# GpSimd instead of VectorE multiplies the weight units by the reciprocals of their block scales, in the attention stage of a two-layer kernel

## What was changed

For 59 of the 68 weight units (8 to 66) VectorE stops after the reciprocals, and GpSimd multiplies the unit by them in place, ahead of its scaling of the unit before. ScalarE then waits for GpSimd's semaphore. The first eight units, the last one, and all units of activations stay with VectorE. The number of operations is unchanged.

```diff
+    def by_pool(i):
+        return NPRE <= i < NWA - 1
+
+    def pool_norms(i):
+        return sum(1 for k in range(i + 1) if by_pool(k))
...
     def act_program(e):
         def unit_big(i):
-            e.wait_ge(sm("u_norm"), i + 1)
+            if by_pool(i):
+                e.wait_ge(sm("u_pnorm"), pool_norms(i))
+            else:
+                e.wait_ge(sm("u_norm"), i + 1 - pool_norms(i))
...
             e.wait_ge(sm("q_step"), step[0])
+            if by_pool(i):
+                e.reciprocal(out=uam[r][:, 0:nb], in_=usc[r][:, 0:nb]).then_inc(sm("u_inv"), 1)
+                return
             inc(e.reciprocal(out=uam[r][:, 0:nb], in_=usc[r][:, 0:nb]))
...
+        def unit_divide(i):
+            r, nb = i % R, width(i) // 16
+            e.wait_ge(sm("u_inv"), pool_norms(i))
+            part = blocks(ubuf[r][:, 0:width(i)], 16)
+            e.tensor_tensor(out=part, in0=part, in1=each16(uam[r], nb), op=ALU.mult).then_inc(sm("u_pnorm"), 1)
+
         def unit_scale(i):
...
+            if i + 1 < NU and by_pool(i + 1):
+                unit_divide(i + 1)
             unit_scale(i)
```

## The computation

```python
def fp4_quant_dequant(x):              # blocks of 16 along the last axis
    xb = x.reshape(shape[:-1] + (shape[-1] // BLOCK, BLOCK))
    scale = jnp.max(jnp.abs(xb), axis=-1, keepdims=True) / 6.0
    scale = jnp.maximum(scale, jnp.float32(1e-12))
    xn = xb / scale
    idx = jnp.searchsorted(_MID, jnp.abs(xn))
    q = _GRID[idx] * jnp.sign(xn) * scale
    return q.reshape(shape)

# layer 0
xn = _layernorm(x)
s = attn(xn, Wq, Wk, We, Wr, Wc, Wo)   # projections, l2norm per head, low rank, Wo
gate = fp4_linear(xn, w_gate)          # both operands through fp4_quant_dequant
h = _silu(gate) * fp4_linear(xn, w_up)
x = x + s * _silu(fp4_linear(h, w_down))
# layer 1: a gated recurrence, then 8 experts of which each token takes 2
x = x + hgrn(_layernorm(x)) * _silu(experts(_layernorm(x)))
```

## Baseline

| what | before |
|---|---|
| time, median of 3 (range), us | 1735.87 (1732.02 to 1817.21) |
| time of the profiled execution, us | 1725.23 |
| its span on the slowest core (core 5), us | 1723.7 |
| spans of the 8 cores, us | 1688.4 to 1723.7 |
| granted TensorE clock, mean of a core | 0.870 to 0.882 |
| VectorE busy over the span, us | 1227.3 (71%) |
| TensorE busy over the span, us | 1200.3 (70%) |
| ScalarE busy over the span, us | 838.3 (49%) |
| GpSimd busy over the span, us | 446.7 (26%) |

### Its profile

The page is one execution under the profiler, slowest core; times in us unless marked ns, Lnnn a source line. Parts: engine busy times, 40 slices in busy tenths (PEclk is TensorE's granted clock), DMA queues, the critical chain, the costliest instruction groups (busy, mean ns, idle before and its releaser), DMA issues.

```text
span 1723.7 us, 22939 instructions; the slowest of 8 cores (1688.4 to 1723.7 us)
## 1 busy us (share of the span) xinstructions
PE 1200.3 (70%) x5828; PEld 549.6 (32%) x5828; DVE 1227.3 (71%) x1646; ACT 838.3 (49%) x1762; POOL 446.7 (26%) x354
## 2 busy tenths in 40 slices
PE   1045566456453476999999999964376998988866
PEld 1022233222121232444444444422133443333322
DVE  6679898988675387588888888727475443436985
ACT  2157667767463122254545545434254444436653
POOL 2212222222122022234344343332800000002432
PEclk9987787687776797999999999977588999999988
DMA  9767887789897289488979998899964554555968
GB/s 190 170 142 162 177 182 180 173 189 189 175 181 190 72 141 145 96 153 168 193 180 203 190 188 181 162 206 317 321 213 105 160 160 126 142 159 203 278 139 228
DMA packets 341058, 307.20 MB, mean 178 GB/s; under 512 B 270124, under 2 KB 277180, under 8 KB 339588
## 3 DMA queue, kind: packets, MB, share of 16 engines
q1 hardware_dynamic: 308548, 187.23, 47.3%
q0 software_dynamic: 19696, 93.36, 26.0%
q10 hardware_dynamic: 12688, 25.17, 4.3%
HBM read 195.68 MB, written 106.17 MB: 175 GB/s over the span
## 4 chain that ended last, share of the span: by engine, by line
PE 31%; DVE 25%; issue 15%; DMA 10%; ACT 8%; SPq 6%; another core or an unknown queue 2%; DVEq 1%; POOL 1%; ACTq 1%; POOLq 0%
PE pp L1684 8%; PE pp L1538 5%; DVE uam L990 5%; PE pp L1540 5%; PE pp L1635 4%; PE pp L1469 4%; DVE ubuf L1005 4%; PE pp L1559 3%; ACT qn_bf L650 3%; SPq L523 3%; DVE uam L996 2%; DMA ubuf<-wg_nat 2%; DMA ubuf<-wd_nat 2%; DVE ci L1103 2%
## 5 line engine op out<-in xcount | busy, mean ns | idle before, releaser
L1310 POOL TENSOR_TENSOR ubig<-ubig,usc 128x1024 bf16<-128x1024 bf16 (+1 forms) x136 | 251.3, 1850 | 711.8 <-DVE ubig L1008 711.8
L1538 PE MATMUL pp<-wgT,xqT 128*128 128x512 bf16 (+1 forms) x816 | 292.5, 366 | 51.5 <-DVE ubuf L985 26.7
L1540 PE MATMUL pp<-wuT,xqT 128*128 128x512 bf16 (+1 forms) x816 | 291.4, 366 | 0.0
L577 ACT ACTIVATE ubig<-ubuf 128x1024 bf16<-128x1024 f32 (+1 forms) x136 | 142.8, 1050 | 270.3 <-DVE ubuf L998 216.9
L1466 PE MATMUL pp<-bias,sel 65*128 65x512 bf16 x102 | 46.0, 451 | 268.1 <-ACT qn_bf L650 164.2
L990 DVE TENSOR_REDUCE uam<-ubuf 128x64 f32<-128x1024 f32 (+1 forms) x136 | 157.8, 1160 | 81.2 <-DMA ubuf<-wd_nat 26.4
L1559 PE MATMUL pp<-wdT,hqT 128*128 128x512 bf16 x748 | 177.5, 392 | 25.0 <-DMA wdT<-wdq_d 16.3
L998 DVE TENSOR_TENSOR ubuf<-ubuf,uam 128x1024 f32<-128x1024 f32 (+1 forms) x136 | 164.7, 1211 | 14.9 <-DVE uam L996 0.9
L1008 DVE SCALAR_TENSOR_TENSOR ubig<-ubig,ubuf 128x1024 bf16<-128x1024 bf16 (+1 forms) x136 | 164.6, 1210 | 14.5 <-DVE ubuf L1005 0.5
L1005 DVE SCALAR_TENSOR_TENSOR ubuf<-ubig,ubuf 128x1024 f32<-128x1024 bf16 (+1 forms) x136 | 162.2, 1193 | 4.7 <-ACT ubig L577 4.7
L1103 DVE SCALAR_TENSOR_TENSOR ci<-rawi,conv_i_sb,ci 128x512 f32<-128x512 f32 (+1 forms) x120 | 80.4, 670 | 109.1 <-ACT ci L793 80.2
(11 more groups left out here) (221 smaller groups left out, 2026.0 us busy)
## 6 DMA issues: line engine op xcount, KB each, us to landing
ys_d<-ysh ACTq DMA_DIRECT2D x78, 256.0 KB, 3.4
xbuf<-xin SPq DMA_DIRECT2D x34, 512.0 KB, 5.8
weE_d<-WeE POOLq DMA_DIRECT2D x32, 512.0 KB, 8.3
wec<-weE_d POOLq DMA_DIRECT2D x8, 2048.0 KB
wim<-wifg_d SPq DMA_DIRECT2D x48, 256.0 KB
ubuf<-wg_nat SPq DMA_DIRECT2D x22, 512.0 KB, 4.4
ubuf<-wu_nat SPq DMA_DIRECT2D x22, 512.0 KB, 4.0
xs_d<-wgT SPq DMA_DIRECT2D x13, 768.0 KB, 5.4
```

Source lines behind the costliest of these rows:

```text
L577: e.activation(out=ubig[i % R][:, 0:width(i)], in_=ubuf[i % R][:, 0:width(i)], func=AF.Abs, scale=BIGK).then_inc(sm("u_big"), 1)
L1310: e.tensor_tensor(out=out, in0=out, in1=each16(usc[r], nb), op=ALU.mult).then_inc(sm("u_full"), 1)
L1538: e.matmul(pp[2 * (s % 3)][:, 0:n], lhs, wgT[:, IFF * k + o:IFF * k + o + n], start=(k == 0), stop=(k == KC - 1))
L1540: ins = e.matmul(pp[2 * (s % 3) + 1][:, 0:n], lhs, wuT[:, IFF * k + o:IFF * k + o + n], start=(k == 0), stop=(k == KC - 1))
```

## Forecast, written ahead of the run

The prediction took each attention tile to be bound by a dependency loop through ScalarE's fixed order, not by busy engines. Later hand-overs cost 29 us, less a quarter for the last tiles: +22 us, 1758 us, within 1728 to 1785.

## Timing with the edit

Run time went up by 1.8%.

| what | before | after |
|---|---|---|
| median of the runs, us | 1732.12 (6 runs, 1722.36 to 1817.21) | 1752.28 (6 runs, 1745.94 to 1839.63) |
| ratio to before, 95% interval | 1 | 1.0175 (1.0117 to 1.0233) |
| time of the profiled execution, us | 1725.23 | 1749.61 |
| its span, core 5, us | 1723.7 | 1748.0 |

By its ratio the kernel became 30 us slower (0.0175 x 1732; the interval goes from 20 to 40 us), which is more than the difference of the medians.

A forecast was written before the change was run, and what follows sets the result against it.

The forecast's parts named there:

- a tile is a ring: Attention stage: one tile's normalization of q to the next's, 23.2 us, through ScalarE's fixed order, with the moved 1.24 us multiply inside.
- GpSimd's multiply of 128x1024 would take 2.5 to 2.9 us: Moved f32 multiply on GpSimd: estimated at twice the undisturbed best of a 128x512 one, 2.5 us, up to 2.9.
- ScalarE would get each unit 1.4 us later: Hand-over of each moved unit to ScalarE: about 1.4 us later, hand-over included.
- a second one in its ring: Tiles whose first unit arrives late behind a load: a second moved unit counts, partly hidden; about 2 us in 8 tiles.
- a three-unit tile would lose 1.4 us and a four-unit tile 2, 29 us in all: Attention tiles: 1.4 us lost in some 9 tiles and about 2 us in 8, 29 us in all.
- the change takes 1.24 us per unit off VectorE: VectorE in the attention stage: 1.24 us less per unit, about 4.3 us per tile, 59 units in 17 tiles.
- a quarter of the loss would be absorbed in the last tiles: Last tiles of the attention stage wait for loads and stores: a quarter taken off 29 us, leaving +22 us.
- The rival that VectorE's relief would win out: VectorE's back-to-back work sets the tiles: up to 73 us off, half giving 1700 us; faster by over 2%: chance 0.05.
- The way to the other side: GpSimd's multiply beside VectorE's rounding takes 3 us or more, both units in each ring: 54 us, 1790 us; chance 0.23.

## Afterwards

### Why the prediction was right, and where it was not

The main cause of the loss is that each weight unit reaches ScalarE later inside the loop that carries one tile to the next: 3.0 us after VectorE's reciprocals and not 1.5. With the multiply left out and two memsets in its place on GpSimd, which read nothing but made ScalarE wait until 3.2 us after the reciprocals, a tile with three units and one with four took 55.6 us together, against 51.1 before and 55.0 in the changed kernel. The kernel then took 1.0145 times the time of before, where the change took 1.0175. With only the 34 units moved that ScalarE takes ahead of the normalization of q, they took 54.8 us; with only the other 25, 51.2, and the time was that of before (ratio 0.9996, 0.9944 to 1.0047). VectorE's two rounding operations, which GpSimd's multiply holds up, took away the relief that was to set against this.

The steps of the prediction:

- That a tile is a ring through ScalarE's fixed order, and that the multiply lies in it: right, and shown by that split of the units. VectorE was busy 91 us in 100 and yet not what set the tiles: with the 59 multiplies gone, 70 us of VectorE's work, the kernel gained 23 us (ratio 0.987), and what it gained fits the shorter way through the ring: a pair of tiles has three such hand-overs, each 1.3 us shorter, and was 3.7 us shorter.
- That GpSimd's multiply of 128x1024 would take 2.5 to 2.9 us: it took 2.54 in the mean, but this was luck. The estimate doubled an f32 128x512 multiply with two full inputs, at its undisturbed best. Undisturbed, the new operation takes 1.93 us; it takes 2.7 because VectorE's first rounding operation starts 0.2 us ahead of it and holds it up.
- That ScalarE would get each unit 1.4 us later: it was 1.5. Half of it came from the collision, which lengthened the multiply from 1.93 to 2.7 us and which this sum did not contain.
- That a tile with four units has a second one in its ring, behind a load that lands late: right. In the kernel after, the chain of waits of such a tile goes from a load of 4.40 us over the first unit's multiply to the second's.
- That a three-unit tile would lose 1.4 us and a four-unit tile 2, 29 us in all: on the core shown they lost 0.9 and 2.6, which over 9 and 8 tiles is again 29. So the sum agrees by luck: one term was too large, the other too small.
- That the change takes 1.24 us per unit off VectorE, and that in four-unit tiles this would hide a part of the loss: this step failed. VectorE's work did not get shorter. Its multiplies fell by 70 us over the kernel and its two rounding operations grew by 82, since the rounding, with both inputs in SBUF, is held while GpSimd's multiply reads SBUF. With GpSimd's operation present and nobody waiting for it, the second rounding took 2.76 us and not 1.23, and the kernel 1.004 times the time of before, where without that operation it took 0.987.
- That a quarter of the loss would be absorbed in the last tiles: less was. At the rate of the tiles in the middle, 3.9 us for two, 31 us would have been lost; the last four tiles lost 4 and not 8, and 26 us had arrived at the last tile's normalization of q. At the end the kernel was 30 us slower against 22 forecast; the interval, 20 to 40 us, just holds the 22.
- The rival that VectorE's relief would win out: it fell on both counts, as there was no relief, and little to be had from one. The way to the other side, a multiply of 3 us or more and 54 us lost, had the right collision and too large a sum: the multiply took 2.7 where VectorE started first, and only every second tile has two such units in its ring.

The two costs are not added up, and the ring shows why. Between the reciprocals and the normalization of q two branches run side by side. One goes over ScalarE: the unit's absolute value, the copy of s, a bias. The other goes over VectorE: two rounding operations, then the reciprocals of q's norms. Before, the first took 4.5 us. With GpSimd's operation added and nobody waiting for it, the second took 4.6 us, and the two tiles took 51.8 us, nearly the 51.1 of before. In the changed kernel the held VectorE was through 4.5 us after the reciprocals, and ScalarE came only after 6.1. So the holding of VectorE eats the relief and the late hand-over makes the loss; the one is hidden behind the other.

The Trainium skill, in "SBUF — State Buffer", section "SBUF: two separate sides", says that a VectorE operation with two SBUF inputs and a GpSimd operation that reads SBUF need the same port, and that the one which starts first keeps it for its whole length. The traces agree, in both orders: a rounding of 1.2 us ahead of a multiply that then takes 2.7 and not 1.93, and a multiply of 1.93 us ahead of a rounding that then takes 2.79. Beside a memset, which reads nothing, the rounding stayed at 1.23 us, and the reduction with one input stayed at 1.21 beside GpSimd's scaling. By that rule the move could relieve VectorE of little for as long as rounding stood next in its program.

What stays open: how much the collision adds in the changed kernel through GpSimd's multiply, which it stretches from 1.93 to 2.7 us inside the hand-over. An estimate: without it ScalarE would get the unit 2.2 us after the reciprocals, and at 2.7 us for each us of delay (47.4 us for the two tiles at 0.15 us, 55.6 at 3.2) they would take about 53 us, so that half of the loss of 3.9 would be left. No run shows this: none had a multiply on GpSimd that VectorE left alone.

### What to carry to other kernels

An engine that is busy 90% need not be what sets the time: follow the loop that carries one tile to the next, and ask of a piece of work that is to move how long it and its hand-overs take inside that loop, not how busy the two engines are. Moving it is free where nothing ahead of the loop's next step waits for it; here the 25 units behind that step moved for free, though without a gain (ratio 0.9996), and the 34 ahead of it made the loss. And before work goes to GpSimd, look at what VectorE runs next: if both read SBUF and VectorE has two inputs there, as the rounding here, they run one after the other, and the relief can come to nothing (here 70 us of multiplies less, 82 us of rounding more).

### What the runs showed of the hardware

- GpSimd's multiply of 128x1024 takes 1.93 us where nothing holds it, whether f32 or bf16, if the second input is a small tile of which each element serves 16; with two full f32 inputs a 128x512 one took 1.25 us at least, 30% more per element.
- A memset of bf16 128x2400 on GpSimd took 2.10 us, 0.87 ns per column.
- The collision shows in the records as longer operations on both engines, not as idle time: VectorE's busy time rose by 16 us with 59 operations fewer. Busy time is no measure of work where two engines exclude each other.
- An operation with one input can be held too: VectorE's short f32 operation behind the block maxima (128x64) took 0.20 us with GpSimd idle, and 0.89 where it started 1.1 us into GpSimd's scaling of 1.93 us, which is until the scaling's end (in the kernel before; 0.88 after). The reduction ahead of it, also with one input, stayed at 1.21.
